# Stacks of score operands filled straight from SBUF, four deep, with one batch per half of the partitions

**Profile.** How to read it: one execution, slowest core, us unless ns; L and a number is a source line. 1 busy time by engine, 2 the same in 40 slices (tenths; PEclk the granted TensorE clock), 3 DMA queues, 4 the chain that set the end, 5 groups by cost and what they waited for, 6 DMA issues and landing times.

```text
span 646.9 us, 13257 instructions
## 1 busy us (share of the span) xinstructions
PE 505.1 (78%) x3204; PEld 273.9 (42%) x3205; DVE 456.2 (71%) x1275; ACT 282.3 (44%) x674; POOL 259.1 (40%) x426
## 2 busy tenths in 40 slices
PE   0468868988789798889714899999999999999300
PEld 0133434444344343444311466665666556656200
DVE  3457657678778787777336578878778777887396
ACT  2136756666567676766600333333333333333100
POOL 7222234455556666644555033333333333333200
PEclk9999889788989999999955899999999999999855
DMA  3778888678778989686565222222222222231296
GB/s 121 197 198 240 228 259 188 186 226 225 215 216 237 257 233 259 188 237 185 199 213 167 68 87 90 82 74 87 79 89 78 84 84 77 90 93 42 68 346 235
DMA packets 97083, 105.57 MB, mean 163 GB/s; under 512 B 14585, under 2 KB 84240, under 8 KB 97040
## 3 DMA queue, kind: packets, MB, share of 16 engines
q1 hardware_dynamic: 88544, 87.34, 47.9%
q0 software_dynamic: 6864, 17.32, 7.9%
q10 hardware_dynamic: 1632, 0.39, 0.3%
HBM read 61.62 MB, written 44.97 MB: 165 GB/s over the span
## 4 chain that ended last, share of the span: by engine, by line
PE 53%; DMA 23%; DVE 7%; POOL 6%; issue 5%; SPq 3%; ACT 2%; ACTq 0%; DVEq 0%; POOLq 0%
PE bank L1009 20%; PE bank L1028 10%; DMA area<-mT 9%; PE bank L920 6%; PE bank L901 6%; PE bank L932 4%; DMA area<-in_ctx 3%; DMA xd<-pay,slots 3%; DVE xs L876 3%; DMA att_raw<-work 3%; POOL xd L502 3%; PE bank L1019 3%; PE bank L1038 2%; SPq L329 1%; DMA stacks<-work 1%
## 5 line engine op out<-in xcount | busy, mean ns | idle before, releaser
L735 DVE TENSOR_REDUCE mx<-bank 128x2 f32<-128x512 f32 x256 | 171.6, 684 | 71.0 <-PE bank L932 65.1
L582 ACT ACTIVATE work<-bank 128x512 f32<-128x512 f32 x256 | 149.6, 604 | 88.3 <-PE bank L920 87.1
L1009 PE MATMUL bank<-wgu,work 128*128 x316 | 151.7, 603 | 2.1 <-ACT work L652 1.6
L557 POOL DMA_INDIRECT yd<-work,idxc x79 | 77.4, 980 | 179.3 <-DVE work L859 175.8
L920 PE MATMUL bank<-area 128*128 128x256 bf16 x512 | 105.0, 290 | 34.6 <-DMA area<-mT 27.3
L932 PE MATMUL bank<-area 96*128 96x256 bf16 x512 | 107.9, 296 | 13.0 <-DMA area<-stacks 11.1
L901 PE MATMUL bank<-work 128*16 128x256 f32 x1024 | 84.4, 404 | 2.7 <-issue 1.8
L1028 PE MATMUL bank<-wdn,work 128*128 x316 | 81.6, 381 | 1.9 <-ACT work L664 1.9
L920 PEld LDWEIGHTS bank<-area 128*128 128x128 bf16 x512 | 35.1, 99 | 108.4 <-ACT work L582 62.0
L502 POOL DMA_INDIRECT xd<-pay,slots x64 | 64.9, 1014 | 24.0 <-issue 12.4
L652 ACT COPY work<-bank 128x256 f32<-128x256 f32 x79 | 29.4, 373 | 103.1 <-PE bank L1019 103.1
(11 more groups left out here) (137 smaller groups left out, 529.6 us busy)
## 6 DMA issues: line engine op xcount, KB each, us to landing
area<-stacks SPq DMA_DIRECT2D x32, 384.0 KB, 5.3
work<-xd SPq DMA_DIRECT2D x79, 136.0 KB, 2.1
wgu<-in_L_ffn_gate_up_proj SPq DMA_DIRECT2D x16, 512.0 KB, 5.7
att_raw<-work SPq DMA_DIRECT2D x32, 256.0 KB
area<-yd SPq DMA_DIRECT2D x16, 512.0 KB, 8.5
stacks<-work SPq DMA_DIRECT2D x16, 384.0 KB, 3.9
stacks<-work SPq DMA_DIRECT2D x32, 192.0 KB, 4.0
area<-in_ctx SPq DMA_DIRECT2D x32, 128.0 KB, 6.9
```

The lines of the kernel that those rows point to most:

```text
L557: nc.gpsimd.indirect_dma_start(out=yd, out_offset=IndexOnAxis(idxc[:, slot:slot + 1], 0), in_=ysb[:, slot], in_offset=None, bounds_check=T ...
L582: nc.scalar.activation(prob[:, j], ST[j % 2][:], ACT.Exp, scale=SCALE).then_inc(S["exp_ready"], 1)
L735: nc.vector.tensor_reduce(mx[:, b, 2 * j:2 * j + 2], S1[j % 2][:].rearrange("p (c l) -> p c l", c=2), AX.X, ALU.max).then_inc(S["max_ready ...
L1009: ins = nc.tensor.matmul(GU[slot % 2][:], xT[:, slot % 2, c * P:(c + 1) * P], wgu[:, e, c], start=(c == 0), stop=(c == HC - 1))
```

**Timings so far.**

| | before |
|---|---|
| time, median of 3 | 654.88 us (652.3 to 654.93) |
| the profiled execution's own time | 648.73 us |
| its span | 646.9 us |
| PE / DVE / ACT / POOL busy | 78% / 71% / 44% / 40% |
| main DMA queue (q1), share of 16 engines | 47.9%, 87.34 MB |
| DMA share, 200 to 250 us | 0.88 |
| mean granted TensorE clock | 0.917 |

**Reference program.**

```python
def attention(q, k, v, gamma):            # q = layernorm(x), k = v = ctx
    qh = q.reshape(B, 8, 8, L); kh, vh = ...      # heads
    qk = einsum('bhdq,bhdl->bhql', qh, kh) / sqrt(8)
    sm = softmax(qk, axis=-1)
    return gamma * einsum('bhql,bhdl->bhdq', sm, vh)

x = x + tanh(g_xattn) * attention(layernorm(x), ctx, ctx, gamma)
x = x + tanh(g_ffn) * experts(layernorm(x))       # top 4 of 16, clamp, sigmoid gate, two products
```

**Change tried.** The host now hands over `x` and the context with rows in the order (channel in head, head), so a tile's row is 64b + 8d + h. Twelve DMAs for each tile copy one part each, SBUF to SBUF, into rows n, n+8, n+16, ... of the stack (n is the product, 0 to 5); the two batches of a tile take the lower and the upper 64 partitions, and the four slots hold four tiles. The maxima keep two parts instead of three and lie in rows 62 and 63 of a half, so a product of scores contracts over 62 or 64 rows. The sums of eight heads accumulate in one 128x256 piece of PSUM, go out in 128 KB from two buffers, and come back as numerators and denominators of full size in the order of the residual. The reciprocal is taken on 128x256 and multiplied at once; the gate's factor has moved to the copy of the values. The residual, and all that follows it, runs one step earlier, and the pipeline has one step less.

```diff
-MROW = 96
-MB_PARTS = 3
+MROW = 62
+MB_PARTS = 2
+ORDER = (0, 2, 4, 6, 1, 3, 5, 7)
...
-        LAST = NT + 5
+        LAST = NT + 4
...
-            def stack_read(s, u, uh, r, b):
-                sp.wait_ge(parts_out[r], 48 * (uh + 1))
-                wait(sp, s, S["scores_T"], PAIRS * (u - 2) + HEADS * (b + 1))
-                src = stacks[bass.ds(u, 1)].rearrange("o (two i) (d a) l -> (o i d) two a l", two=2, a=PAIRS)
-                slot = 2 * r + b
-                sp.dma_start(stk[0:STK, slot], src[:, :, HEADS * b:HEADS * (b + 1)]).then_inc(stk_in[slot], 16)
+            def stack_load(u, side):
+                slot = u % 4
+                sp.wait_ge(S["split_ready"], u + 1)
+                if u >= 4:
+                    sp.wait_ge(S["scores_T"], PAIRS * (u - 3))
+                for n, part in enumerate(SIDES[side]):
+                    sp.dma_start(stk[n::DH, slot, side], parts[:, u % 2, part]).then_inc(stk_in[slot], 16)
...
+            def sums_out(u, b):
+                n = 2 * u + b
+                sp.wait_ge(S["o_copied"], n + 1)
+                sp.dma_start(att_raw[n], osb[:, b]).then_inc(o_out[b], 16)
+            def sums_in(u, b):
+                r = u % 2
+                sp.wait_ge(o_out[b], 16 * (u + 1))
+                if u >= 2:
+                    sp.wait_ge(S["x1_ready"], u - 1)
+                src = att_raw[2 * u + b].rearrange("(h two d) l -> two d h l", two=2, d=DH)
+                for two in range(2):
+                    sp.dma_start(nd[64 * b:64 * (b + 1), r, two], src[two]).then_inc(nd_in[r], 16)
...   # SyncE's step t: context of t+3, stack_load(t+1, 0), sums_out(t-2, 1), stack_load(t+1, 1), sums_in(t-2, 1),
...   # sums_out(t-1, 0), expert weights, sums_in(t-1, 0)
-                link = chain(pool, S["mpart_link"], 3, n)
+                link = chain(pool, S["mpart_link"], 1, n)
                 link(nc.gpsimd.tensor_copy(mpart[:, b, 0], mx[:, b]))
-                link(nc.gpsimd.tensor_tensor(mrem[:, b], mx[:, b], mpart[:, b, 0], ALU.subtract))
-                link(nc.gpsimd.tensor_copy(mpart[:, b, 1], mrem[:, b]))
-                nc.gpsimd.tensor_tensor(mpart[:, b, 2], mrem[:, b], mpart[:, b, 1], ALU.subtract).then_inc(S["mpart_ready"], 1)
+                nc.gpsimd.tensor_tensor(mpart[:, b, 1], mx[:, b], mpart[:, b, 0], ALU.subtract).then_inc(S["mpart_ready"], 1)
...
-                nc.scalar.copy(osb[:], PV[:]).then_inc(S["o_copied"], 1)
+                nc.scalar.copy(osb[:, n % 2], PV[:, 0:L]).then_inc(S["o_copied"], 1)
...
                     if s.on(2) and at == 13:
                         u, uh, r = s.tile(2)
-                        dve.wait_ge(nat_in[r], 32 * (uh + 1))
-                        wait(dve, s, S["rd_out"], 16 * (u - 1))
-                        nc.vector.reciprocal(rden[:, r], den[:, r]).then_inc(S["pow_link"], 1)
+                        dve.wait_ge(nd_in[r], 64 * (uh + 1))
+                        nc.vector.reciprocal(nd[:, r, 1], nd[:, r, 1]).then_inc(S["recip"], 1)
...
-                    ins = nc.tensor.matmul(PV[32 * jj:32 * jj + 2 * DH, quad * L:(quad + 1) * L],
-                                           vt[:, r, c, HEADS * b + j], prob[:, j, c * L:(c + 1) * L],
-                                           start=(c == 0), stop=(c == 1))
+                    at = 4 * DH * (HEADS * b + ORDER[j]) - 2 * DH * quad
+                    ins = nc.tensor.matmul(PV[32 * jj:32 * jj + 4 * DH, 0:L],
+                                           vt_flat[:, r, c, at:at + 4 * DH], prob[:, j, c * L:(c + 1) * L],
+                                           start=(quad == 0 and c == 0), stop=(quad == 1 and c == 1))
...
-                            ins = nc.tensor.matmul(S1[j % 2][:, c * L:(c + 1) * L],
-                                                   stk[0:MROW, slot, 0, j, c * P:(c + 1) * P],
-                                                   stk[0:MROW, slot, 1, j], start=True, stop=True)
+                            ins = nc.tensor.matmul(S1[j % 2][:, c * L:(c + 1) * L],
+                                                   stk[lo:lo + MROW, slot, 0, ORDER[j], c * P:(c + 1) * P],
+                                                   stk[lo:lo + MROW, slot, 1, ORDER[j]], start=True, stop=True)
```

More of the change, by code:

```diff
@@ L62, in flamingo_gated_kernel @@
     out_rows = out.rearrange("b c l -> (b c) l")
-    stacks = nc.dram_tensor("stacks", [NT, 2 * NPROD, P, L], BF16, kind="Internal").ap()
-    att_raw = nc.dram_tensor("att_raw", [NB * 2, P, L], F32, kind="Internal").ap()
-    rden_dram = nc.dram_tensor("rden_dram", [NB * HEADS, L], F32, kind="Internal").ap()
+    att_raw = nc.dram_tensor("att_raw", [NB, P, L], F32, kind="Internal").ap()
     xd = nc.dram_tensor("xd", [ROWS, PW], F32, kind="Internal").ap()
@@ L88, in flamingo_gated_kernel @@
         area = sb("area", [P, 3 * 4096], F32)
-        cs = area[:, 0:512].rearrange("p (s l) -> p s l", s=2)
-        cv = area[:, 512:1024].rearrange("p (s l) -> p s l", s=2)
+        ctx = area[:, 0:1024].rearrange("p (s l) -> p s l", s=4)
+        qf = area[:, 3072:3328]
+        kr = area[:, 3328:3584]
+        osb = area[:, 3584:4096].rearrange("p (s l) -> p s l", s=2)
         stk = area[:, 4096:12288].bitcast(BF16).rearrange("p (s two j l) -> p s two j l", s=4, two=2, j=HEADS)
@@ L95, in flamingo_gated_kernel @@
         bias_gu = area[:, E * H:E * H + E * F2].rearrange("p (e f) -> p e f", e=E)
-        work = sb("work", [P, 7680], F32)
+        work = sb("work", [P, 8704], F32)
         prob = work[:, 0:4096].rearrange("p (s l) -> p s l", s=HEADS)
[L99 to L103, removed]
+        vt = work[:, 4096:6144].rearrange("p (s c j v) -> p s c j v", s=2, c=2, j=PAIRS)
+        vt_flat = work[:, 4096:6144].rearrange("p (s c f) -> p s c f", s=2, c=2)
+        nd = work[:, 6144:7168].rearrange("p (s two l) -> p s two l", s=2, two=2)
+        parts = work[:, 7168:8704].bitcast(BF16).rearrange("p (s n l) -> p s n l", s=2, n=6)
         Q3, Q2, Q1, K1, K2, K3 = range(6)
+        SIDES = ((Q3, Q2, Q1, Q2, Q1, Q1), (K1, K1, K1, K2, K2, K3))
         xt = work[:, 0:4 * PW].rearrange("p (s f) -> p s f", s=4)
@@ L182, in flamingo_gated_kernel @@
             scores scores_T max_ready exp_ready pv_ready mpart_ready mpart_link m_T m_T_copied
-            v_T v_T_copied o_copied rden_ready x1_ready x1_link stats2 stats2_link rstd2 h_ready h_T
+            v_T v_T_copied o_copied recip x1_ready x1_link stats2 stats2_link rstd2 h_ready h_T
             h_T_copied logits route_link route1 ranks route2 scattered counts table_link tile_rows_ready tile_rows_T table_ready stacks_set half_set zpay_set late_link late_consts
             x_T x_T_copied gu_ready act_T act_T_copied y_ready y_copied biased gate_ready sig_ready act_link
-            act_ready dest_ready wts_link wts_ready exp_w fin_ready rd_out zero_in x_in_next x_in_late setup_link sum_link pow_link""".split()
+            act_ready dest_ready wts_link wts_ready exp_w fin_ready zero_in x_in_next x_in_late setup_link sum_link""".split()
         S = {n: sem(n) for n in names}
-        parts_out = [sem(f"parts_out{i}") for i in range(2)]
         stk_in = [sem(f"stk_in{i}") for i in range(4)]
         mrow_in = [sem(f"mrow_in{i}") for i in range(4)]
[L191 to L195, removed]
+        ctx_in = [sem(f"ctx_in{i}") for i in range(4)]
+        o_out = [sem(f"o_out{i}") for i in range(2)]
+        nd_in = [sem(f"nd_in{i}") for i in range(2)]
         sc_out = [sem(f"sc_out{i}") for i in range(2)]
@@ L264, in tile_rows @@
         def tile_rows(rows, u):
-            return rows[bass.ds(P * u, P)].rearrange("(a d) l -> d a l", d=DH)
+            return rows[P * u:P * (u + 1)]
         def experts_of(eng, quarter):
@@ L303, in slot_bias @@
             def slot_bias(slot, part):
-                sp.wait_ge(S["scores_T"], HEADS * (2 * NT - 3 + slot))
+                sp.wait_ge(S["scores_T"], PAIRS * (NT - 3 + slot))
                 bias_load(bias_gu, gate_up_b, 4 * slot + 2 * part, 2)
[L309 to L315, removed]
-            def body(s):
[L318 to L326, removed]
+            def sums_out(u, b):
[10 more added lines that the diff above has]
+                    sp.dma_start(nd[64 * b:64 * (b + 1), r, two], src[two]).then_inc(nd_in[r], 16)
+            def body(s):
+                t = 2 * s.half + s.odd
+                if s.on(-3):
+                    u = t + 3
+                    if u >= 4:
+                        sp.wait_ge(S["v_T"], u - 3)
+                    sp.dma_start(ctx[:, u % 4], tile_rows(ctx_rows, u)).then_inc(ctx_in[u % 4], 16)
+                if s.on(-1):
+                    if t == -1:
+                        sp.wait_ge(S["stacks_set"], 2)
+                    stack_load(t + 1, 0)
                 if t == 0:
@@ L329, in body @@
                         sp.dma_start(xs[:, v], tile_rows(x_rows, v)).then_inc(S["x_in_late"], 16)
[L331 to L334, removed]
+                if s.on(2):
+                    sums_out(t - 2, 1)
```

(151 more changed lines are left out.)

34 lines of the change are left out of this document (13 added, 21 removed).

**Estimate beforehand.** The prediction took TensorE, the in-order engine all others feed, to wait mostly for the small maxima DMA. From 655 us, +3 for the steady part (-20 + 18 + 5), -10 drain and -5 start gave 643 us, range 624 to 668.

**Effect.** New time over old: 1.094, so slower.

The kernel became slower: 722.19 us in the median of 4 runs (714.19 to 738.63) against 653.59 us before. The ratio is 1.094, with a 95% interval of 1.087 to 1.102; it goes by the undisturbed runs alone (713.58 to 714.55 us here), while the profiled execution, 738.63 us with a span of 736.8 us, is the longest of all, so that lengths read from its trace show more than the usual loss.

The account below looks back on a forecast made before the run.

Parts of the forecast that it names:

- waits taken away: Attention steps: TensorE's waits for the maxima DMA and stack reads go, at best 28 us less, likelier 20.
- the reciprocal: VectorE, right after the maxima DMA's issue: 128x256 instead of 128x32, 1.3 us more per tile, +18 us.
- SyncE's lateness: Attention steps: twelve stack DMAs a tile, some 0.5 us of issue each, make SyncE late with the sums, +5 us.
- the drain: After attention: two buffers take one outgoing DMA of sums off the path, and one whole step goes, -10 us.
- the start: Start of the kernel: the 6.61 us wait for the context goes, of which 5 us were counted.
- The small DMA of the maxima: Puts row maxima into the stack in each attention step; to land in about 4 us instead of 5.47.
- the stack's waits: TensorE's waits for the stack in attention, 22.2 us for maxima and 5.8 for reads, were to vanish.
- The strongest way to slower: Attention: numerators and denominators reach VectorE late, stopping maxima and scores 2.5 us in 14 steps: 678 us; slower overall 0.22.

**Why the prediction was wrong.**

The main cause of the measured outcome is the row count of the score products. In the kernel before they contracted over 96 and 128 rows of the array, half of them or more zeros or unused; the change packed them into 62 and 64, and TensorE then stayed at 1.2 GHz for nearly all of attention. Shown in both directions: the kernel before with 48 and 64 rows and nothing else changed took 763.68 us instead of 649.48, and the kernel after with 126 and 128 rows took 661.23 us instead of 722.19, which is 1.7% above the kernel before instead of 9.4%. At the lower clock the two matmuls of a score product take 0.43 us instead of 0.22, TensorE is busy for 94% of the time, and a step grows from 17.6 to 25.6 us. The rows need not contribute anything: those left out in the first of these runs held zeros on one side and -1 on the other. Rows with zeros on both sides were not tried.

The step that failed: the prediction summed waits taken away (-20 us), the reciprocal (+18), SyncE's lateness (+5), the drain (-10) and the start (-5), and took TensorE's own time for unchanged, because the same 3204 matmuls with the same 256 columns were to run. It never asked what clock they would run at; they ran at the lower one, and TensorE was busy for 626.8 us instead of 505.1. Busy for 49.99 of 50 us with 48 and 64 rows TensorE stayed at 1.2 GHz, and busy for 84% with 126 and 128 rows it had a granted clock of 0.97. The Trainium skill, in "TensorE: Matmul & The Clock Gate", Part 1, ties the gate to how busy TensorE has been. These runs do not bear that out as the whole rule. By that rule one would have forecast a better clock for a kernel with fewer waits. The same page of the Trainium skill, in "Why this matters for your kernels", says that a single product over 32 rows takes as long as one over 128. For 64 rows the traces agree, at equal clock: 417 ns in the median with 64 rows and 408 in the mean for the 96-row products of the first 30 us, both at 1.2 GHz, and 273 ns with 64 or 128 rows at 2.4 GHz.

Point by point:

- The small DMA of the maxima was to land in 4 us instead of 5.47, and the stack's waits to vanish. Right in kind and better in size: 2.74 us in the one case in the chain with full rows (126 and 128), and no DMA among TensorE's waits in that run from 100 to 300 us. At 1.2 GHz it is worth nothing, since TensorE is then the limit by itself.
- The reciprocal: 1.6 us forecast, 1.74 measured. Its price was put at 18 us; it was 9.5 us with full rows (661.23 us, against 651.71 with the reciprocal cut to 32 columns), and in the kernel after the same cut did not change a step at all (25.62 against 25.63 us). With full rows part of the time saved went into VectorE's wait for the denominators (13.6 us in 200 instead of 6.6).
- SyncE's lateness was put at 5 us: each of the stack DMAs takes about 0.6 us to issue, and twelve took 7.9 us of a step (3.81 and 4.10 us for six each). With full rows VectorE waited 6.6 us in 200 us for the denominators, and SyncE's issuing was 16% of the chain of work that ended last; but that run issues six DMAs a tile more than the change does. What twelve would cost at the higher clock was not measured.
- The drain was to gain 10 us and gained about 4: from the end of the last value products to the first expert matmul are 32.3 us (419.4 to 451.7), where it was 36.0 (322.2 to 358.2). One outgoing DMA is left in the chain instead of two in a row, but it took 7.05 us. And the first of the two ended at 322.26 us, just as the last value products did (322.17), so the second buffer by itself could save next to nothing.
- The start gained 9 us where 5 were forecast: the second product of scores starts at 32.1 instead of 41.1 us.
- The rest of the change, without the rows, was to bring -12 us. With full rows the kernel came out 1.7% above the one before, with six DMAs more per tile and 2 MB loaded at a bad place; what a version without those would take was not tried.
- The strongest way to slower was named as the late denominators, with 678 us. In the kernel after VectorE waited for them only twice (8.3 us in all), with full rows for 6.6 us in 200; so that is not what made the kernel slower, and that some forecast lay at 678 us, nearer to the measured time, is no merit of its mechanism.

Left open: which mix of row counts is enough (96 and 128 were, 48 and 128 were not), and whether rows alone or rows times columns matter; and where the 40 to 50 us between the kernel before with few rows (763.68) and the kernel after (722.19, shortest run 713.58) go. Start and drain account for some 12 of them in the profiles; a few stretches at the higher clock, which the first never had, are the likeliest rest, but that is argued and not shown.

**What to carry to other kernels.**

Before packing matmuls into fewer rows of the array, look at the clock they hold: rows that add nothing, with zeros on one side, cost no time by themselves (273 ns with 64 or 128 rows) and may be what keeps TensorE at 2.4 GHz. When a change touches only the shape of matmuls, compare the mean duration of the same group before and after first; it tells the clock even where the granted clock is recorded as 1.00. And a cost or a saving counts only where its resource still sets the step: of the 18 us put down for the reciprocal 9.5 showed at the higher clock, and none in a step at the lower.

**What the runs showed of the hardware that was not expected.**

- TensorE busy without a pause stays at 1.2 GHz when its score products use 48 and 64 rows (shortest of the 1024 score matmuls 367 ns), and one 48-row product in turn with one of 128 rows is enough to hold it there most of the time (752.03 us).
- The granted clock reads 1.00 from the start of a trace to its first recorded fall, with matmuls of 416 ns that are the same as those under 0.50.
- At 1.2 GHz each score product (two matmuls) takes 0.54 us where 48 and 128 rows alternate, and 0.43 us where 48 and 64 do, except right behind a value product over 128 rows, where it takes 0.54 too. The Trainium skill, in "TensorEngine Tiling (Array Packing)", section "Key Properties", says that changing the tiling mode drains the engine; the 0.11 us more agree with it, though no run shows that this is the reason.
- A reciprocal of 128x256 on VectorE takes 1.74 us, of 128x32 0.34 us: 6.2 ns for each column more (1.3 ns a column for the maxima's reduction, 0.68 us for 128x512).
